# Who sorts the second half of the query and key weights at the start of a ViT tower kernel, and what the first projections wait for

## The diff under test

GpSimd and ScalarE no longer copy anything into `qk_w`. After part "start" VectorE copies half 1 of q and k in two copies of four head pairs each, ahead of its two copies of v. TensorE begins part "first" when three of the four sorting copies are counted, and waits for the fourth ahead of step m = 4.

```diff
@@ gpsimd
             work(Part("start"))
             pool.wait_ge(qkv_landed[1], 16)
-            by_kind = qkv_raw[:].rearrange("p k (m c s) -> p k s m c", m=PAIRS, s=3)
-            pool.tensor_copy(qk_w[:, 1, :, 1], by_kind[:, 1, 1]).then_inc(qk_sorted, 1)
@@ vector
             work(Part("start"))
             dve.wait_ge(qkv_landed[1], 16)
+            by_pair = qkv_raw[:].rearrange("p k (m c s) -> p k m s c", m=PAIRS, s=3)
+            for m in (slice(0, PAIRS // 2), slice(PAIRS // 2, PAIRS)):
+                dve.tensor_copy(qk_w[:, 1, m], by_pair[:, 1, m, 0:2]).then_inc(qk_sorted, 1)
             for k in range(KH):
                 dve.tensor_copy(v_by_side(k), by_side[:, k, 2]).then_inc(v_sorted, 1)
             dve.wait_ge(qk_sorted, 4)
@@ scalar, in work(part)
                     from_ring(score, part, "tok0", h1[:, 0], lambda bank: bank[:, 0:HID])
-                    if part.kind == "start":
-                        act.wait_ge(qkv_landed[1], 16)
-                        by_kind = qkv_raw[:].rearrange("p k (m c s) -> p k s m c", m=PAIRS, s=3)
-                        act.activation(qk_w[:, 1, :, 0], by_kind[:, 1, 0], ACT.Copy).then_inc(qk_sorted, 1)
@@ tensor, in qk(part, m)
+                if part.kind == "first" and m == PAIRS // 2:
+                    pe.wait_ge(qk_sorted, 4)
                 proj.wait_empty(pe, part, step)
@@ tensor
             work(Part("start"))
-            pe.wait_ge(qk_sorted, 4)
+            pe.wait_ge(qk_sorted, 3)
             first = Part("first")
             work(first)
```

## The program it belongs to

```python
qkv = X @ W_qkv                        # X: tokens x 256, W_qkv: 256 x 3072
qkv = qkv.reshape(b, s, h, d, 3)       # the kind (q, k, v) is the innermost index
q, k, v = (qkv[..., 0], qkv[..., 1], qkv[..., 2])
scores = jnp.einsum('bqhd,bkhd->bhqk', q, k) / d ** 0.5
weights = jax.nn.softmax(scores, axis=-1)
attn = jnp.einsum('bhqk,bkhd->bqhd', weights, v)
h = h + attn.reshape(b, s, h * d) @ W_out
```

## The kernel as it stood

| | before |
|---|---|
| three executions, us | 699.2, 699.51, 695.96 |
| profiled execution: time, span | 698.96 us, 697.2 us |
| TensorE matmul busy | 663.6 us, 95% |
| VectorE busy | 347.1 us, 50% |
| ScalarE busy | 247.9 us, 36% |
| GpSimd busy | 197.1 us, 28% |
| granted TensorE clock, mean | 0.984 |
| chain of waits that ended last | TensorE 89%, DMA 4%, VectorE 3%, GpSimd 1%, ScalarE 1% |

### One profiled run, no edit

How to read it: one execution, slowest core, us unless ns; L and a number is a source line. 1 busy time by engine, 2 the same in 40 slices (tenths; PEclk the granted TensorE clock), 3 DMA queues, 4 the chain that set the end, 5 groups by cost and what they waited for, 6 DMA issues and landing times.

```text
span 697.2 us, 16642 instructions
## 1 busy us (share of the span) xinstructions
PE 663.6 (95%) x6641; PEld 551.0 (79%) x6641; DVE 347.1 (50%) x830; ACT 247.9 (36%) x554; POOL 197.1 (28%) x266
## 2 busy tenths in 40 slices
PE   5898999999999999999999999998799999999994
PEld 5776776886886887788688688677699998999994
DVE  1326458458548746845845963877435302221221
ACT  0215145226326325424622732451243332323220
POOL 2252105104314312410511431331333152434321
PEclk9999999999999999999999999999689999999998
DMA  9970130240041022023014000002994999999500
GB/s 208 327 192 9 47 93 2 64 102 0 30 115 21 30 76 59 10 65 90 0 34 131 0 30 1 1 33 96 381 376 160 378 383 322 329 347 330 171 6 0
DMA packets 46584, 88.04 MB, mean 126 GB/s; under 512 B 2814, under 2 KB 34335, under 8 KB 44560
## 3 DMA queue, kind: packets, MB, share of 16 engines
q1 hardware_dynamic: 41984, 76.55, 34.3%
q0 software_dynamic: 3632, 9.37, 4.1%
q10 hardware_dynamic: 928, 1.57, 0.8%
HBM read 74.11 MB, written 13.50 MB: 126 GB/s over the span
## 4 chain that ended last, share of the span: by engine, by line
PE 89%; DMA 4%; DVE 3%; issue 1%; POOL 1%; ACT 1%; ACTq 0%; SPq 0%; DVEq 0%; POOLq 0%
PE proj L1299 37%; PE score L1661 11%; PE proj L1364 8%; PE proj L1480 8%; PE score L1314 5%; PE turn L1418 5%; PE mix L1459 3%; PE mix L1441 3%; PE score L1387 3%; PE score L1404 2%; DMA qkv_raw<-in_L_attn_W_qkv 2%; PE turn L1325 1%; DMA features<-patches 1%; PE mix L1299 1%; PE score L1624 1%
## 5 line engine op out<-in xcount | busy, mean ns | idle before, releaser
L1299 PE MATMUL proj<-zT,qk_w 128*128 128x256 f32 x512 | 117.0, 382 | 2.8 <-POOL qk_w L558 2.1
L1299 PEld LDWEIGHTS proj<-zT,qk_w 128*128 128x128 f32 x512 | 94.9, 190 | 17.7 <-POOL qk_w L558 2.3
L1299 PE MATMUL proj<-slot_inT,stream_w 128*128 128x128 f32 x736 | 89.2, 280 | 5.1 <-ACT slot_inT L1246 5.1
L1299 PEld LDWEIGHTS proj<-slot_inT,stream_w 128*128 128x128 f32 x736 | 87.9, 196 | 7.0 <-ACT slot_inT L1246 5.8
L1661 PE MATMUL score<-stream_w,midT 128*128 128x256 f32 x368 | 83.6, 380 | 0.0
L1661 PEld LDWEIGHTS score<-stream_w,midT 128*128 128x128 f32 x368 | 68.1, 190 | 8.3
L521 POOL TENSOR_TENSOR fprobs<-fprobs,rsum_f 128x512 f32<-128x512 f32 x32 | 32.7, 1042 | 133.9 <-DVE rsum_f L683 133.9
L1263 ACT ACTIVATE midT<-proj,b_now 128x128 f32<-128x128 f32 x112 | 32.0, 369 | 95.2 <-PE proj L1299 95.2
L1480 PE MATMUL proj<-out_w_sb,oT 128*128 128x256 f32 x256 | 59.4, 384 | 1.3 <-ACT oT L1075 0.5
L1364 PE MATMUL proj<-v_w,zT 128*64 128x512 f32 x256 | 58.5, 598 | 0.0
L1480 PEld LDWEIGHTS proj<-out_w_sb,oT 128*128 128x128 f32 x256 | 47.3, 190 | 10.2 <-ACT oT L1075 2.5
(11 more groups left out here) (198 smaller groups left out, 1092.2 us busy)
## 6 DMA issues: line engine op xcount, KB each, us to landing
stream_w<-in_L_ffn_w SPq DMA_DIRECT2D x46, 1024.0 KB, 9.8
image_rows<-in_x SPq DMA_DIRECT2D x7, 768.0 KB, 5.3
patches<-patch_rows SPq DMA_DIRECT2D x7, 768.0 KB, 4.3
features<-patches SPq DMA_DIRECT2D x14, 384.0 KB, 4.8
kept_rows<-kept SPq DMA_DIRECT2D x8, 512.0 KB, 2.9
qkv_raw<-in_L_attn_W_qkv SPq DMA_DIRECT2D x2, 1536.0 KB, 9.6
out_w_sb<-in_L_attn_W_out SPq DMA_DIRECT2D x1, 1024.0 KB, 13.8
b_rows<-in_L_ffn_b SPq DMA_DIRECT2D x1, 1024.0 KB, 17.2
```

Source lines behind the costliest of these rows:

```text
L1299: ins = pe.matmul(out_ap, lhsT, rhs, start=(n == 0), stop=(n == len(pairs) - 1))
```

## Forecast, written ahead of the run

The prediction took TensorE, busy 95% of the span after the first 50 us, to bound the kernel. Starting 2.1 us earlier less a 1.1 us stall gave 1.0 us gain: 698.2 us, range 696.2 to 699.7.

## Measured

About level: a run takes 0.39% less time than it did.

The changed kernel takes 696.48 us (median of 20 executions, 694.15 to 700.63) against 699.45 us of the kernel before (median of 20, 695.96 to 701.39): ratio 0.9961, 95% interval 0.9945 to 0.9977. By the interval that is 1.6 to 3.8 us less.

A forecast was written before the change was run, and what follows sets the result against it.

The forecast's parts named there:

- the sum: Over the whole kernel: TensorE's start 2.1 us earlier, minus a 1.1 us stall, gives a net gain of 1.0 us.
- TensorE is freed by GpSimd's copy of 3.16 us: Ahead of the first projections: that copy holds TensorE until 34.95 us; without it TensorE starts near 32.85, 2.1 us earlier.
- Half of it is lost again: At step 5: TensorE wants step 3's bank at 41.78 us, VectorE empties it at 42.85, so it stalls 1.1 us.
- Later waits shift along: In the first group: later waits lie between the engines and move with the earlier start; no size given.
- the busy TensorE hands the gain to the end: After the first 50 us: TensorE is busy 95% of the span and hands any shift of its start on.
- GpSimd's small loads: During the image transfer: issued about 3.1 us earlier, could land images 3.1 us later, 701.3 us; slower by over 0.5%: 0.03.
- Net gain 1.0 us: Whole kernel: 2.1 us from the earlier start less the 1.1 us stall, giving 698.2 us.

## Review

### Why the prediction came out as it did

The forecast was 698.2 us, 1.0 us less than before, within 696.2 to 699.7, and most likely within 0.5%. The measured 696.48 us lies in the range and within 0.5%, but the gain was nearly three times the forecast one, and the larger part of it came by a way that the sum does not have. That the time still fell into the range, 0.3 us from its lower end, is in part luck: the range covers a spread of the executions of which the prediction doesn't say where it comes from. **The main cause of the measured gain is TensorE's granted clock, not the earlier start.** The mean granted clock rose from 0.9844 (93 executions of the kernel before) to 0.9885 (20 of the changed one); at 0.50 us for each 0.001, fitted over 197 executions of nine kernels, that is 2.0 of the 2.5 us between the two means (699.25 and 696.71 us). At equal clock the changed kernel is 0.5 us shorter, give or take 0.4 (95% interval).

Point by point:

- *TensorE is freed by GpSimd's copy of 3.16 us and would start 2.1 us earlier.* Right: 34.95 us before, 32.98 after, just behind the first VectorE copy of these weights, which began at 32.05 and took half of 1.65 us. With an idle time of 2.2 us put back ahead of the projections the changed kernel took 699.29 us, no less than before; at equal clock this lost 1.4 us.
- *Half of it is lost again, since the next images land no earlier and VectorE copies them before it empties the bank of step 3.* Right in kind, a little too large: the stall was 0.74 us, not 1.1, mainly as the image copy took 1.22 us and not 1.46. At the first scores TensorE was 0.95 us ahead (51.59 against 52.54 us). When the projections waited for all the sorting copies again, TensorE started at 33.97 us and stalled 0.21 us, and the kernel took 696.32 us, as the changed one: the stall takes nearly all that the weaker wait wins.
- *Later waits shift along, and the busy TensorE hands the gain to the end.* Wrong in a small term. VectorE needs 0.51 us instead of 0.38 at the jump of the loop, and a turn takes 57.22 us instead of 57.10; six turns cost 0.7 us. That is most of the 1 us won at the start, which fits that only 0.5 us is left at equal clock, and that the changed kernel with its idle time put back is 0.9 us longer than the kernel before (give or take 0.5). It isn't TensorE's added wait that does this, for it stayed when that was taken out. What in the engines' programs makes the jump longer was not tried.
- *GpSimd's small loads, issued 3.1 us earlier, could delay the images.* They were hardly earlier: GpSimd's first issue began at 32.20 us instead of 34.84, but took 3.14 us (0.77 before the change) while VectorE copied, and the second came at 35.34 us instead of 35.60. The images landed at 40.75 us, against 40.63. The Trainium skill, "SBUF — State Buffer", section "SBUF: two separate sides", has this rule: GpSimd can't write the descriptors of its DMAs while VectorE copies float32 within SBUF. By that rule the feared delay would not occur, and the trace agrees, with the 3.14 us.
- *Net gain 1.0 us.* This is the step that failed: the sum has no term for the granted clock. The prediction saw that the executions before differ by 3.5 us, but gave no cause for it and treated it as something that the change doesn't move. It is in the main the spread of the clock, and the change moved it: a mean clock of 0.985 or less came in 67 of 93 executions before and in 3 of 20 after.

Where the clock falls is seen in the profiles. In the kernel before it was half from 491 to 502 us, at the change from the tower to the experts, after matmuls of 7 columns; the changed kernel ran the same instructions at full clock, entered that part 1.4 us behind and left it 1.2 us ahead. (A second low spell, 505 to 512 us before and 501 to 508 us after, is in both.) Across ten profiled executions, the three with a mean clock of 0.984 had 0.72 to 0.77 granted between 485 and 515 us, the seven others 0.83 to 0.89. Filling the 1.7 us of idle time at 480 us with matmuls, down to 0.4 us, left the kernel before at 699.27 us, so that idle time isn't what brings the long low spell.

What in the change raises the clock is settled in part. Matmuls alone in the 2.1 us in which TensorE idled at 33 us, with the start as before, took the kernel before to 698.17 us and a mean clock of 0.9866: 0.0022 up, 1.1 us by the clock. The mirror, that idle time put back into the changed kernel, took its clock from 0.9885 to 0.9860, 0.0025 down, 1.2 us. So the idle time of TensorE at 33 us has a part in it, in both runs about half of the 2.0 us, though with 12 executions each these steps of the clock are uncertain by 0.0016. It is not the whole: seven matmuls further on, ahead of the loop, with the idle time at 33 us left as it was, raised the clock of the kernel before as much, to 0.9868, and the kernel took 698.07 us, by the ratio of 0.9993 (0.9975 to 1.001) no slower for more work. They filled another idle time of TensorE, of 0.66 us, and delayed the work behind by 0.74 us, and which of the two moved the clock is not shown. The same matmuls left the changed kernel at 696.50 us and 0.9891. Which shift or which idle time gives which clock stays open. The Trainium skill, "TensorE: Matmul & The Clock Gate", section "What's actually happening", says that the unit which grants the clock goes by TensorE's recent activity and isn't reset when a kernel starts. By that rule an unchanged program can meet its low spells in other places each time, and the runs agree: two profiles of the kernel before had 0.72 and 0.89 between 485 and 515 us. Why 67 of 93 executions fell on the slow side before and 3 of 20 after is shown by no run here.

### What to carry to other kernels

Where the executions of one kernel differ by more than the change is worth, look at the granted clock of each before calling it noise: fit time against clock, and ask of a change both what it does at equal clock and whether it moves the clock. An idle stretch of TensorE costs its own length and can cost as much again in clock: here 2.2 us of it cost 1.4 us at equal clock and 1.2 us by the clock. A gain that comes from the clock isn't bound to the change that brought it: matmuls that do no work, in two places of the kernel before, brought about half of the clock's part in either place. And an edit meant as a pure delay has to be looked up in the trace, as part of it may fall into idle time. Ahead of a bank copy that waits for a DMA, an earlier start is worth only what the DMA leaves of it.

### What the runs showed of the hardware that was not expected

- Seven matmuls that do no work, which delay the work behind them by 0.74 us, left the kernel before no slower (median 698.07 against 699.4 us, ratio 0.9993, 0.9975 to 1.001), through the granted clock (0.9844 to 0.9868).
- The clock fell to half near 491 us in the kernel before although TensorE's longest idle time in the 20 us before it was 1.7 us, and that idle time could be filled to 0.4 us without effect. In another execution of it the clock fell at 35 us, behind an idle time of 2.13 us.
- A half-rate spell costs less than its clock cycles: 0.001 of mean clock is 0.70 us of the span, and the fit gives 0.50 us. A likely reason, not shown by a run of its own, is that TensorE waits for transfers or other engines in part of these spells anyhow. In the changed kernel it waited 3.4 us for the first gathered rows near 500 us, which it reached earlier at the higher clock.
- GpSimd's first DMA issue took 3.14 us during VectorE's copies and, in the kernel before, 0.77 us after them.
- VectorE's jump at its loop took 0.13 us longer in each turn (0.51 against 0.38 us) in a kernel whose loop bodies are unchanged; the code ahead of the loop differs on four engines, and which part of it does this is not shown.
